# Rows normalised by ScalarE, output rows one tile later, and a last tile in halves, in a conditional residual kernel

## What was changed

`xhat` and the normalised `ht` are written by ScalarE as `Identity(scale*x + bias)`, for which GpSimd adds one small operation per root (`nm = -mean*rstd`). VectorE's output norm and row of a tile move one step later (tile n-2 in step n), the row is written in place into a residual buffer `xb` that is four deep, and loops are unrolled four times. The embedding of tile n+2 is computed in step n, ahead of the H product; the transpose of `ht` is moved ahead of the T product and the S product ahead of the W2 product. The gathers of a tile are issued as one and two. Orders in the start are rearranged. For the last tile, the W2 product is computed in two column halves into two banks, the next to last tile's W2 product is moved around the last z transpose, and the last two roots are Sqrt on ScalarE and reciprocal on VectorE.

```diff
+UNROLL = 4
-FIRST, LAST = PRE0 + NPRE + 1, TILES - 3
+FIRST, LAST = PRE0 + NPRE + 1, TILES - 5
-        xb = sb("xb", [P, 2, D])
+        xb = sb("xb", [P, UNROLL, D])
-        y = sb("y", [P, 2, D])
@@ scalar: new
+            def x_norm(f):
+                m, s = f.plus(-1), f.slot
+                act.wait_ge(r1_ready, f.count())
+                if m.exists():
+                    act.wait_ge(h1_part, m.count())
+                    act.wait_ge(t_ready, m.count())
+                    act.wait_ge(s_ready, m.count())
+                nc.scalar.activation(xhat[:, :], x1[:, s, :], ACT.Identity, bias=nm[:, 0:1], scale=rs[:, 0:1]) \
+                    .then_inc(xhat_ready, 1)
+            def h_norm(f):
+                act.wait_ge(r2_ready, f.count())
+                if f.plus(-1).exists():
+                    act.wait_ge(hT, f.count(extra=0))
+                nc.scalar.activation(ht[:, :], h1[:, :], ACT.Identity, bias=nm[:, 1:2], scale=rs[:, 1:2]) \
+                    .then_inc(hn_ready, 1)
@@ scalar step
-                if kept(c) and f.exists():
-                    embedded(f)
-                    silu(c)
-                else:
-                    silu(c)
-                    if f.exists():
-                        embedded(f)
+                if kept(n):
+                    x_high(a)
+                silu(c)
+                if f.exists():
+                    x_norm(f)
                 z_high(c)
-                if a.exists():
-                    x_high(a)
                 if m.exists():
                     h_high(m)
+                if a.exists() and not kept(n):
+                    x_high(a)
                 if f.exists():
+                    s_high(f)
+                if a.exists():
+                    embedded(a)
+                if f.exists():
+                    h_norm(f)
                     t_high(f)
-                    s_high(f)
@@ tensor step (after)
+                if m.exists() and not kept(m):
+                    product(HID[m.slot], xop[:, m.slot, :, :, :], W1[:, X, :, :, :], True, False)
+                if f.exists():
+                    expand(f)
+                if m.exists():
+                    low_rank(m).then_inc(x_free, 1)
+                    transpose_h(m)
+                if m.exists():
+                    t_product(m, BACK if kept(m) else range(KC))
                 transpose_z(c)
                 if m.exists():
-                    t_product(m, BACK if kept(m) else range(KC))
-                    transpose_h(m)
-                second_product(c)
-                if m.exists():
                     s_product(m)
+                if not is_last(m):
+                    second_product(c)
                 if f.exists():
                     transpose_t(f)
                     transpose_s(f)
                 if m.exists():
+                    offsets(m)
+                if a.exists():
+                    embed(a)
+                if m.exists():
                     h_product(m)
@@ tensor, end
+            second_product(before_last, FRONT)
+            transpose_z(last)
+            second_product(before_last, BACK)
+            for half in range(2):
+                n0, n1 = half * D // 2, (half + 1) * D // 2
+                for c in range(KC):
+                    ...   # three matmuls of 256 columns
+                done.then_inc(last_half, 1)
@@ gpsimd rstd, for which 0 and 1
                 nc.gpsimd.tensor_tensor(rs[:, which:which + 1], ve[:, which:which + 1], mhalf[:, :],
-                                        ALU.pow).then_inc(done, 1)
+                                        ALU.pow).then_inc(pool_part, 1)
+                nc.gpsimd.tensor_scalar(nm[:, which:which + 1], mv[:, which, 0:1], rs[:, which:which + 1], -1.0,
+                                        ALU.mult, ALU.mult).then_inc(done, 1)
@@ gpsimd residual
-                if f.plus(-2).exists():
-                    pool.wait_ge(y_ready, f.count(extra=-1))
+                if old.exists():                                   # old = f.plus(-UNROLL)
+                    pool.wait_ge(stored[f.row], old.row_count(16))
@@ gpsimd step (after)
+                    rstd(0, f, mv1_ready, r1_ready)
+                    x_low(a)
+                    gather_class(a)
+                    h_first(f)
+                    rstd(2, b, mv3_ready, r3_ready)                # b = n.plus(-2)
+                    rstd(1, f, mv2_ready, r2_ready)
+                    gather_rest(a)
+                    residual(f)
@@ vector step (after)
+                    first_sum(f)
+                    x_stats(f)
                     ...   # z = HID + stash, for kept tiles
+                out_stats(b)
+                    scale_rows(f)
+                    scaled(f)
+                z_split(c)
+                out_scaled(b)
+                    h_split(m)
+                    h_stats(f)
+                out_row(b)
+                    s_split(f)
+                    stacked(a)
+                    h_gain(f)
+                    one_hot(a)
+                    t_split(f)
@@ vector, end
+            z_split(last)
+            out_stats(before_last)
+            out_scaled(before_last)
+            last_rows(0)                     # bias and statistics of the first 256 columns
+            ...                              # reciprocal, row of the next to last tile
+            last_rows(1)
+            ...                              # aggregate, scale by gbc, reciprocal
+            for half in range(2):
+                ...                          # row of 256 columns, then stored by itself
```

More of the change, by code:

```diff
@@ L70, in __init__ @@
     def __init__(self, s, i=None):
-        self.s, self.i, self.slot, self.batch = s, i, s % 2, s % 2
+        self.s, self.i, self.slot, self.batch, self.row = s, i, s % 2, s % 2, s % UNROLL
     def plus(self, k):
@@ L94, in is_first, with is_last @@
     return t.i is None and t.s == 0
+def is_last(t):
+    return t.i is None and t.s == TILES - 1
 def kept(t):
@@ L105, in steps @@
         emit(Tile(n))
[L106 to L109, removed]
+    with eng.Fori(0, (LAST - FIRST) // UNROLL) as i:
+        for n in range(FIRST, FIRST + UNROLL):
+            emit(Tile(n, i))
+    for n in range(LAST, TILES):
         emit(Tile(n))
@@ L280, in build @@
         xT_in, x0_in, idx_in, rep_in = sem2("xT_in"), sem2("x0_in"), sem2("idx_in"), sem2("rep_in")
-        pw_in, ct_in, sg_in, stored = sem2("pw_in"), sem2("ct_in"), sem2("sg_in"), sem2("stored")
+        pw_in, ct_in, sg_in = sem2("pw_in"), sem2("ct_in"), sem2("sg_in")
+        stored = [sem(f"stored{i}") for i in range(UNROLL)]
         x_hi, x_lo, x_free, x_used, oh_ready = sem("x_hi"), sem("x_lo"), sem("x_free"), sem("x_used"), sem("oh_ready")
@@ L430, in step @@
             def step(n):
-                a = n.plus(2)
+                a, done = n.plus(2), n.plus(-3)
+                if done.exists():
+                    store(done)
                 if a.exists():
+                    if kept(n):
+                        load_x(a)
                     load_rows(a)
-                    load_x(a)
-                if n.plus(-2).exists():
-                    store(n.plus(-2))
+                    if not kept(n):
+                        load_x(a)
             def store(c):
+                pair = c.pair()
                 sp.wait_ge(y_ready, c.count())
-                sp.dma_start(outv[c.batch, bass.ds(c.pair(), 1), :, :].rearrange("o p n -> (o p) n"),
-                             y[:, c.slot, :]).then_inc(stored[c.slot], 16)
+                sp.dma_start(outv[c.batch, bass.ds(pair, 1), :, :].rearrange("o p n -> (o p) n"),
+                             xb[:, c.row, :]).then_inc(stored[c.row], 16)
             steps(sp, step, 1)
-            store(Tile(TILES - 1))
-            for s in range(2):
-                sp.wait_ge(stored[s], 16 * TILES // 2)
+            store(Tile(TILES - 3))
+            store(Tile(TILES - 2))
+            last = Tile(TILES - 1)
+            for half in range(2):
+                n0, n1 = half * D // 2, (half + 1) * D // 2
+                sp.wait_ge(y_ready, last.count() + half)
+                sp.dma_start(outv[last.batch, last.pair(), :, n0:n1], xb[:, last.row, n0:n1]).then_inc(
+                    stored[last.row], 16)
+            for s in range(UNROLL):
+                sp.wait_ge(stored[s], 16 * (TILES // UNROLL + (s == last.row)))
         @block.scalar
@@ L588, in _, with root @@
             z_high(t0)
-            x_high(t2.plus(1))
+            h_norm(t2)
+            embedded(t2.plus(1))
+            s_high(t2)
             t_high(t2)
-            s_high(t2)
             def step(n):
-                a, f, m, c = n.plus(2), n.plus(1), n, n.plus(-1)
-                if kept(c) and f.exists():
-                    embedded(f)
-                    silu(c)
-                else:
-                    silu(c)
-                    if f.exists():
-                        embedded(f)
```

(125 more changed lines are left out.)

229 lines of the change are left out of this document (117 added, 112 removed).

## The computation

```python
# step 0: a low-rank weight for each batch, decoded from a condition vector
U = (mu @ W_dec + b_dec).reshape(B, 513, 30)
param = einsum('bik,kj->bij', U, V)
x = x + (x @ param[:, :-1] + param[:, -1:])
# step 1
h = ln(x, pw_g[path], pw_b[path]);  h = ln(h, cp_g[comp], cp_b[comp])
t = ln(x, tm_g[comp], tm_b[comp]);  s = ln(x, ms_g[scale], ms_b[scale])
m, n, r = (x + mlp_ln(state_i) for the three state vectors)   # one row per batch
cat = concat(w[0]*h, w[1]*t, w[2]*m, w[3]*n, w[4]*r, w[5]*s)  # w = softmax(aw)
out = x + ln(silu(cat @ int_W1 + int_b1) @ int_W2 + int_b2, int_g, int_be)
```

## The kernel as it stood

| | |
|---|---|
| median time | 667.28 us |
| profiled execution | 665.57 us, its span 663.7 us |
| granted TensorE clock | 0.977 |
| TensorE matmul busy | 593.9 us (89%) |
| VectorE busy | 456.4 us (69%) |
| GpSimd busy | 383.4 us (58%) |
| ScalarE busy | 157.1 us (24%) |
| `xhat` on VectorE (L1132) | 32 passes, 547 ns each |
| chain that ended last | PE 59%, DVE 12%, POOL 11%, issue 10% |

### Profiler output for the unedited kernel

One profiled execution on the slowest core, in us unless ns is written; L12 is line 12 of the kernel. 1 busy time (PEld: TensorE's weight loads), 2 busy tenths in 40 slices (PEclk: granted clock), 3 DMA queues, 4 the chain that ended last, 5 costly groups with the idle time before them and its releaser, 6 DMA issues.

```text
span 663.7 us, 9039 instructions
## 1 busy us (share of the span) xinstructions
PE 593.9 (89%) x2912; PEld 457.5 (69%) x2912; DVE 456.4 (69%) x808; ACT 157.1 (24%) x278; POOL 383.4 (58%) x438
## 2 busy tenths in 40 slices
PE   0897887977999999998899999999999999999982
PEld 0454454455777777777778888888888888888861
DVE  3410277467887888888887787877787878777731
ACT  3332242231222222222222222222222222222110
POOL 1022333555777776677777767677676767666410
PEclk9999798989999999999999999999999999999996
DMA  8999961523434443444434444443444433343000
GB/s 296 404 403 376 387 244 62 173 90 131 131 131 131 131 132 130 131 134 140 143 108 132 132 131 130 130 130 130 130 130 130 130 130 130 130 130 112 17 31 16
DMA packets 52968, 101.99 MB, mean 154 GB/s; under 512 B 10430, under 2 KB 22974, under 8 KB 52812
## 3 DMA queue, kind: packets, MB, share of 16 engines
q1 hardware_dynamic: 39728, 58.52, 25.8%
q0 software_dynamic: 12160, 42.04, 19.6%
q10 hardware_dynamic: 1052, 1.07, 0.5%
HBM read 93.10 MB, written 8.39 MB: 153 GB/s over the span
## 4 chain that ended last, share of the span: by engine, by line
PE 59%; DVE 12%; POOL 11%; issue 10%; DMA 4%; SPq 1%; ACT 1%; POOLq 0%; DVEq 0%; ACTq 0%
PE bank L634 16%; PE bank L635 15%; PE bank L636 15%; PE bank L628 5%; DMA ring<-in_W_dec 4%; POOL rs L892 3%; DVE bn L1094 3%; POOL xb L938 2%; POOL ve L888 2%; DVE st L1145 2%; POOL ctt L911 2%; PE bank L622 2%; DVE ops L1089 2%; POOL sgt L911 2%; PE bank L685 1%
## 5 line engine op out<-in xcount | busy, mean ns | idle before, releaser
L634 PE MATMUL bank<-W,ops 128*128 128x512 f32 x432 | 178.2, 412 | 6.5 <-DVE ops L1089 6.5
L635 PE MATMUL bank<-W,ops 128*128 128x512 f32 x432 | 171.0, 396 | 0.0
L636 PE MATMUL bank<-W,ops 128*128 128x512 f32 x432 | 170.8, 395 | 0.0
L634 PEld LDWEIGHTS bank<-W,ops 128*128 128x128 f32 x432 | 82.8, 192 | 34.5 <-issue 14.8
L522 ACT ACTIVATE ops<-bank 128x512 fp32r<-128x512 f32 x96 | 53.9, 594 | 184.4 <-PE bank L628 184.4
L636 PEld LDWEIGHTS bank<-W,ops 128*128 128x128 f32 x432 | 82.4, 191 | 18.2
L635 PEld LDWEIGHTS bank<-W,ops 128*128 128x128 f32 x432 | 82.8, 192 | 14.6
L938 POOL TENSOR_TENSOR xb<-x,bebc 128x512 f32<-128x512 f32 x32 | 41.7, 1304 | 67.1 <-DVE y L1228 67.1
L1089 DVE TENSOR_TENSOR ops<-bank,ops 128x512 fp32r<-128x512 f32 x96 | 63.0, 683 | 17.6 <-ACT ops L522 17.6
L927 POOL TENSOR_TENSOR h<-xhat,pwt 128x512 f32<-128x512 f32 x32 | 57.6, 1800 | 22.1 <-DVE xhat L1132 22.1
L888 POOL TENSOR_SCALAR ve<-mv 128x1 f32<-128x1 f32 x96 | 30.5, 318 | 62.6 <-DVE mv L1098 58.3
(11 more groups left out here) (123 smaller groups left out, 1035.9 us busy)
## 6 DMA issues: line engine op xcount, KB each, us to landing
ring<-in_W_dec SPq DMA_DIRECT2D x16, 960.0 KB, 12.2
xraw<-in_xT SPq DMA_DIRECT2D x32, 256.0 KB
x<-in_x SPq DMA_DIRECT2D x32, 256.0 KB, 5.9
out<-y SPq DMA_DIRECT2D x32, 256.0 KB
ring<-in_int_W SPq DMA_DIRECT2D x4, 1024.0 KB, 13.6
mnr<-in_int_W SPq DMA_DIRECT2D x12, 256.0 KB, 8.3
stash<-in_xT SPq DMA_DIRECT2D x12, 256.0 KB, 11.8
idxrep<-in_rows SPq DMA_DIRECT2D x64, 32.0 KB, 5.4
```

The costliest lines, as they stand in the source:

```text
L634: nc.tensor.matmul(bank[:, :], op[:, HI, c, :], w[:, HI, c, :], start=start and c == 0, stop=False)
L635: nc.tensor.matmul(bank[:, :], op[:, HI, c, :], w[:, LO, c, :], start=False, stop=False)
L636: last = nc.tensor.matmul(bank[:, :], op[:, LO, c, :], w[:, HI, c, :], start=False, stop=stop and c == KC - 1)
```

## A guess before measuring

From about 360 us it took TensorE to bound the full tiles and a VectorE-GpSimd ring the kept ones; savings of 17 + 4.5 + 1 = 22.5 us from 667.3 gave 644.8, forecast as 645 us, range 635 to 658.

## Measured

Faster: a run takes 4.3% less time than it did.

The changed kernel takes 637.51 us (median; 636.32 to 639.83) where the kernel before took 667.41 us in the same comparison. The ratio is 0.9567, with a 95% interval of 0.9544 to 0.9590: 29.9 us, or 4.3%, faster. The time lies in the forecast range of 635 to 658 us, near its lower end; the forecast value was 645 us.

A forecast was written before the change was run, and what follows sets the result against it.

The forecast's parts named there:

- TensorE bounds the full tiles, VectorE and GpSimd the kept ones: Whole kernel from about 360 us: full tiles 16.6 us on TensorE; twelve kept tiles about 16.0 us, with TensorE gaps.
- TensorE alone needs 13.8 us a kept tile, the ring holds it at 16: Kept tiles: 16.6 - 12 x 0.23 = 13.8 us on TensorE; the other 2.2 us from VectorE and GpSimd waiting on each other.
- The four-deep buffer cuts that wait: Kept tiles: the buffer cuts GpSimd's wait for the output row before the next residual, 24.8 us over eleven tiles.
- Two passes of 0.55 us off VectorE give room: Kept tiles: two passes of about 0.55 us each leave VectorE; GpSimd gains a small operation per root.
- VectorE busy for 12.1 us and so with little room, hence 14.6 us a kept tile and 17 us saved: Kept tiles: VectorE's long chain from S transpose to T split keeps them above 13.8 us; 12 x 1.4 = 17 us saved.
- Nothing changes in the full tiles: Full tiles: TensorE never stands still in about 16.6 us, so work taken off VectorE brings nothing.
- The strongest way to slower: Fixed orders make a ring through S transpose, ScalarE and VectorE: 18 full tiles stall about 1 us each, 680 us; slower 0.07.
- The end gives 4.5 us: End: the next to last W2 product fills the wait and the halves shorten what follows, about 4.5 us saved.
- The start gives 1 us: Start: the rearranged orders save 1 us, with several us of uncertainty either way.

## Review

### Why the change was faster, and where the prediction was right and wrong

The change made the kernel 29.9 us faster (667.4 to 637.5 us). The main cause lies in the kept tiles, those whose X product was made beforehand: the twelve steps of that stretch give 17.9 of the 27.7 us between the two profiled spans. Before, each kept tile took 15.94 us in a closed ring of VectorE and GpSimd (root, xhat, norms, output row, residual, gathers, next root), while TensorE needed only about 14. The change takes the output row out of that ring, and a tile now mostly takes TensorE's own 14.06 us, at times 14.5 to 14.7. The number that shows the ring is a run of the kernel before in which only the residual was made one tile later, at the same place of GpSimd's order: 652.9 us instead of 666.2, and kept tiles of 14.65 us, with nothing taken off VectorE. Of 1.49 us gained per tile on average, that one edit gives 1.13. The row's move alone does not carry the changed kernel, though: it also needs the two normalising passes on ScalarE, without which it gains nothing (670.0 us).

Point by point:

- **TensorE bounds the full tiles, VectorE and GpSimd the kept ones.** Right for the kernel before: 84 matmuls in 16.6 us of the full tiles, with TensorE busy throughout, against 73 in 16.0 us of the kept ones, with a gap before each low-rank sum.
- **TensorE alone needs 13.8 us a kept tile, the ring holds it at 16.** Right, and 0.3 us too low: after, most come at 14.06 us with no gap. The forecast named the residual's wait for the row as part of the ring, and the run with the residual moved alone confirmed it.
- **The four-deep buffer cuts that wait.** Wrong as a mechanism. With the buffer kept and the residual made to wait for the output row of the same step, the kernel took 637.9 us, no change. What opened the ring is that the row belongs to the tile before and stands ahead in VectorE's order, so that it is written about 4 us before GpSimd comes to the residual (256.96 and 260.80 us). The move needs three rows of buffer in place of two; the fourth did nothing.
- **Two passes of 0.55 us off VectorE give room.** Half right. On its own the move costs time: in the kernel before, with both norms on ScalarE, kept tiles took 17.3 us and the kernel 699.1 us, since the passes lie in the ring, and VectorE stood 2.6 and 2.0 us a tile waiting for them. But the new orders need it: the changed kernel with both norms put back on VectorE took 670.0 us, no better than before. That loss, 3.6 us a kept tile, is larger than the 1.1 us of the passes, as VectorE's `tt` (x normalised times a gathered row) and the low part of the stack (the operand of the low-rank sum) then fall beside GpSimd's work and take 2.11 and 2.04 us instead of 0.68 and 0.28.
- **VectorE busy for 12.1 us and so with little room, hence 14.6 us a kept tile and 17 us saved.** The saving is nearly right, 17.9 us, but not for the reason given. VectorE is busy for 10.99 us in 14.0, because its other passes became shorter too: over the whole kernel the median of `st` (x normalised times the other gathered row) fell from 1.18 to 0.69 us and that of a 128 x 128 cast from 0.87 to 0.23, now clear of GpSimd's passes. So the steps come at 14.2 us on average up to the last two, and mostly at TensorE's own pace.
- **Nothing changes in the full tiles.** Wrong, and the largest miss against the change: they cost 8.5 us more, 17.25 us a tile instead of 16.72. The strongest way to slower had a new ring there, of about 1 us a tile; delays of that kind exist, at less than half that price and along another path. GpSimd's low part of x now stands ahead of its h_first (the product that begins `h1`) and waits for ScalarE's high part and the load of x; the second norm and the transpose of `ht` follow in the same line. With that load made independent of the X product and issued first, full tiles took 16.86 us and the kernel 630.9 us. The last 0.14 us a tile has a likely source that no run took apart: the starts of neighbouring matmuls of 512 columns lie 230 ns apart in the full tiles before, and 233 ns apart both in the changed kernel and in that with the early load, at the same granted clock of 1.00, about 0.2 us a tile over some 60 of them. Why they lie further apart stays open.
- **The end gives 4.5 us.** Mis-sized: 9.5 us. From the silu of tile 30 to the end of the last row it is 26.4 us before and 22.9 after, 3.5 us, close to what was forecast. The other 6.0 us lie behind the last row, where 8.3 us became 2.3, and the forecast had no term for them. In the kernel before, the last data have moved by about 657 us and SyncE is through with its waits at 657.7, yet the span ends at 663.7. What runs until then is GpSimd's closing DRAIN, an instruction of the program's end that all engines wait for: it starts with GpSimd's last root, at 654.0 us, and takes 9.5 us. In the changed kernel the last two roots are made without GpSimd, so the same DRAIN runs from 612.5 to 622.0 us, hidden behind the last products. It takes 9.5 us in all eight traces; the kernels with the old end (residual moved, norms by ScalarE) have 8.3 us behind the last row, all those with the new end 2.3. The rows (duration ns min, median, max, and start), before and then after:

```profile
L125 POOLq DRAIN  x1: 9510/9510/9510, 654.0 to 654.0; - x1
```

```profile
L135 POOLq DRAIN  x1: 9507/9507/9507, 612.5 to 612.5; - x1
```

- **The start gives 1 us.** Mis-sized: 8.9 us, or 6 to 9 us by the four other kernels that keep the changed start, whose silu of tile 2 starts at 162.7 to 165.6 us (171.7 before). With the norms put back on VectorE it still starts at 162.7 us, so the norms are not the sum of it; that the rearranged orders of the start are is argued by what remains, and no run put them back. The gaps that closed show in TensorE's busy time from 100 to 160 us: 47.7 us before and 54.5 us after. The granted clock there was 0.89 and 0.94 before and 1.00 after, so part of the gain is faster matmuls.

The sum was short by 7.4 us: the start and the end gave 12.8 us more than forecast, the kept tiles 0.9 more, and the full tiles took 8.5; the remaining 2.2 us are the difference between the medians' gain (29.9) and the spans' (27.7). That the time fell inside the range is in part luck: a loss of 8.5 us and a gain of 6 us behind the last row, neither of them foreseen, nearly cancel.

The rows for the start, busy time by stretch (PE, PEld, DVE, ACT, POOL, clock, DMA share, GB/s), first of the kernel before, then after:

```profile
100.00:130.00 30.00, 25.14 (x120) 14.09 (x122) 17.79 (x32) 7.48 (x10) 14.89 (x15) 0.89 0.38 119
130.00:160.00 30.00, 22.56 (x118) 15.31 (x111) 21.58 (x33) 6.80 (x13) 15.47 (x16) 0.94 0.27 88
```

```profile
100.00:130.00 30.00, 27.35 (x161) 15.83 (x159) 18.92 (x34) 10.57 (x14) 17.31 (x22) 1.00 0.62 200
130.00:160.00 30.00, 27.18 (x130) 21.14 (x131) 23.23 (x37) 10.49 (x20) 21.26 (x24) 1.00 0.28 84
```

### What to carry to other kernels

When the period of a stage equals no engine's busy time, write down the ring that closes it, and first try to move the one instruction that links two engines at the step's end; here that alone was worth 13.4 us, while moving two passes off VectorE, the busier engine of the ring, cost 33 us. Two parts of a change can be worth nothing or less apart (699.1 and 670.0 us against 666.2) and much together, so neither is priced by its passes' lengths. Look at what runs behind the last useful instruction: work that ends late on GpSimd can hold the end of the kernel. And check the stretch that was at its limit before: an order that is right for one kind of tile (a load that can start early) can close a new ring in another.

### What the runs showed of the hardware

**VectorE and GpSimd hold each other up.** A VectorE pass of 128 x 512 with two operands in SBUF took 0.68 us when no GpSimd elementwise pass ran beside it, and 1.75 to 2.40 us when it began shortly before or during a GpSimd elementwise pass; a 32 x 128 pass of 0.28 us took 2.04 us and ended just behind the GpSimd residual (264.15 and 263.99 us). The Trainium skill, "SBUF — State Buffer", section "SBUF: two separate sides", has a rule for this: the pair of ports that both engines use is an exclusive lock, and between a VectorE operation with two SBUF inputs and a GpSimd operation that reads SBUF, the one that starts first holds it for its whole instruction while the other waits. The traces agree that one of the two is held up whole and not stretched in proportion: the 512-wide VectorE passes end 0.56 us behind GpSimd's, nearly their own length (255.67 and 255.11 us, 419.92 and 419.35, 421.59 and 421.03). In the kernel before, `tt` starts 0.04 us ahead of GpSimd's multiplication for h, and there it is GpSimd's pass that is longer, 1.80 us in place of 1.30. The recorded starts do not show who comes first: the pass of 2.11 us has a start 0.25 us ahead of GpSimd's and the one of 2.04 us a start 0.6 us ahead, each while a GpSimd gather was running. The low part of z, which reads one operand from PSUM, kept its 0.68 us at 421.50 us beside GpSimd's low part of x (421.00 to 422.71 us).

**GpSimd's closing DRAIN takes 9.5 us.** It starts with GpSimd's last root and took 9.5 us in each of the eight traces, whether it stood at the end of the span (654.0 to 663.5 us before) or earlier (612.5 to 622.0 after). VectorE's took 0.8 and 0.9 us in the same two.

**The clock in the last product.** In the kernel before, TensorE had stood for 0.69 and 1.41 us around the last z transposes and then did the first eight matmuls of the last W2 product at 0.43 us each, in place of 0.23; the mean granted clock from 646 to 650 us is 0.61, so it stood at the lower of the levels of 1.2 and 2.4 GHz for most of that time. After, the W2 product of the tile before fills most of those waits and the clock stays at 1.00. These are the stretches of the end, before and then after:

```profile
646.00:650.00 4.00, 3.23 (x8) 2.56 (x9) 0.69 (x1) 0.00 (x0) 0.00 (x0) 0.61 0.00 0
```

```profile
626.00:630.00 4.00, 3.48 (x27) 2.85 (x25) 3.61 (x9) 1.51 (x3) 0.00 (x0) 1.00 0.00 0
```
